# When GpSimd splits and offsets, and where a four-layer kernel puts its filler matmuls

**Profiler page.** The page is one execution under the profiler, slowest core; times in us unless marked ns, Lnnn a source line. Parts: engine busy times, 40 slices in busy tenths (PEclk is TensorE's granted clock), DMA queues, the critical chain, the costliest instruction groups (busy, mean ns, idle before and its releaser), DMA issues.

```text
span 483.8 us, 8176 instructions
## 1 busy us (share of the span) xinstructions
PE 438.0 (91%) x2857; PEld 323.3 (67%) x2857; DVE 317.2 (66%) x760; ACT 238.6 (49%) x443; POOL 109.3 (23%) x166
## 2 busy tenths in 40 slices
PE   8879999999999999998999888899997797999566
PEld 4758889999999999777999665464543343444225
DVE  3737787777777777657433876631569764176995
ACT  3656767777677776445344222254337124413722
POOL 4660007124040000125150451600002220010400
PEclk9989999999999999979999997999999998999979
DMA  6959700000000000000000000000000000000001
GB/s 162 267 148 105 45 1 2 0 0 0 0 0 0 0 1 1 0 1 1 1 1 0 0 1 0 2 1 1 1 0 1 1 1 0 1 2 0 0 1 45
DMA packets 29086, 9.66 MB, mean 20 GB/s; under 512 B 18015, under 2 KB 28545, under 8 KB 29057
## 3 DMA queue, kind: packets, MB, share of 16 engines
q1 hardware_dynamic: 27804, 8.66, 10.7%
q10 hardware_dynamic: 1253, 0.61, 0.4%
HBM read 8.74 MB, written 0.52 MB: 19 GB/s over the span
## 4 chain that ended last, share of the span: by engine, by line
PE 67%; DVE 20%; ACT 5%; issue 3%; DMA 2%; SPq 1%; POOL 1%; DVEq 0%; ACTq 0%; POOLq 0%
PE bank L896 6%; PE bank L501 6%; PE bank L503 6%; PE bank L502 6%; PE bank L1037 6%; PE bank L886 5%; PE bank L885 5%; PE bank L496 4%; PE bank L917 3%; PE bank L1229 3%; PE bank L1234 2%; PE bank L1208 2%; DVE unit_max L1868 2%; DVE max L2089 2%; DVE hT L2265 2%
## 5 line engine op out<-in xcount | busy, mean ns | idle before, releaser
L496 PE MATMUL bank<-ones 128*128 128x512 f32 (+1 forms) x142 | 69.7, 622 | 3.1 <-POOL ident L572 1.8
L1838 DVE TENSOR_TENSOR probT_lo<-bank,probT_hi 128x512 fp32r<-128x512 f32 (+1 forms) x80 | 55.1, 689 | 23.7 <-ACT probT_hi L1513 23.6
L1513 ACT ACTIVATE probT_hi<-bank 128x512 fp32r<-128x512 f32 (+1 forms) x80 | 47.6, 595 | 42.6 <-PE bank L896 42.6
L1831 DVE TENSOR_REDUCE neg_max<-bank 128x1 f32<-128x589 f32 x64 | 49.2, 768 | 20.2 <-PE bank L886 18.9
L1504 ACT ACTIVATE shared<-bank,neg_max 128x589 f32<-128x589 f32 x64 | 48.0, 749 | 6.7 <-DVE neg_max L1831 6.7
L660 POOL TENSOR_TENSOR rstd<-var_eps,minus_half 128x4 f32<-128x4 f32 x14 | 14.7, 1049 | 159.1 <-DVE var_eps L1785 159.1
L896 PE MATMUL bank<-ident,shared 128*128 128x128 f32 (+1 forms) x320 | 48.0, 272 | 0.4 <-ACT shared L1504 0.4
L496 PEld LDWEIGHTS bank<-ones 128*128 128x128 f32 x142 | 26.8, 206 | 27.3 <-issue 23.9
L896 PEld LDWEIGHTS bank<-ident,shared 128*128 128x128 f32 (+1 forms) x320 | 39.8, 142 | 2.7 <-ACT shared L1504 0.6
L2089 DVE TENSOR_REDUCE max<-bank 128x8 f32<-128x616 f32 x32 | 24.0, 794 | 17.1 <-PE bank L1163 17.0
L2011 DVE SCALAR_TENSOR_TENSOR x_residual<-bank,gate,x_residual 128x128 f32<-128x128 f32 x64 | 17.9, 345 | 22.3 <-PE bank L1037 22.3
(11 more groups left out here) (381 smaller groups left out, 1005.3 us busy)
## 6 DMA issues: line engine op xcount, KB each, us to landing
shared<-in_mask_Bx16xSxS_bk SPq DMA_DIRECT2D x8, 154.0 KB, 7.9
shared<-in_L_xattn_Wkv SPq DMA_DIRECT2D x8, 128.0 KB, 4.6
w<-in_L_ffn_W SPq DMA_DIRECT2D x1, 1024.0 KB
shared<-in_L_xattn_Wq SPq DMA_DIRECT2D x4, 128.0 KB, 5.4
x_residual<-in_x ACTq DMA_DIRECT2D x2, 256.0 KB, 5.4
shared<-in_L_xattn_Wo SPq DMA_DIRECT2D x4, 128.0 KB, 5.3
out_x<-x_residual SPq DMA_DIRECT2D x1, 256.0 KB, 2.3
out_x<-x_residual SPq DMA_DIRECT2D x2, 128.0 KB, 1.8
```

What stands on the lines that cost most here:

```text
L496: nc.tensor.matmul(bank[:, at, 0:blocks * P].rearrange("p (n m) -> p n m", n=blocks), ones[:], ones[:].unsqueeze(1).to_broadcast([P, block ...
L1513: nc.scalar.activation(probT[HI][0:n, SLOT[c], :], bank[0:n, PT_BANK[b][c], :], ACT.Copy)\
L1831: nc.vector.tensor_reduce(neg_max[:, b, i:i + 1], scores0(i), AX.X, ALU.max, negate=True)\
L1838: nc.vector.tensor_tensor(probT[LO][0:n, SLOT[c], :], bank[0:n, PT_BANK[b][c], :], probT[HI][0:n, SLOT[c], :].bitcast(F32), ALU.subtract). ...
```

**Old kernel.**

| what | us |
|---|---|
| time, median of 3 runs (lowest to highest) | 482.29 (479.91 to 489.06) |
| profiled execution: its own time, and its span | 485.79, 483.8 |
| PE busy; DVE busy; ACT busy; POOL busy | 438.0 (91%); 317.2 (66%); 238.6 (49%); 109.3 (23%) |
| 46 to 200, the heads of layer 0: PE busy; granted clock | 152.67 of 154; 1.00 |
| 24 to 30, before them: PE busy; granted clock | 4.66 of 6; 0.72 |
| 394 to 408, layer 3's scores: PE busy; granted clock | 9.94 of 14; 1.00 |
| 408 to 413, behind them: PE busy; granted clock | 4.89 of 5; 0.66 |
| DVE's norm of four tiles, first and second batch (L1805, at 15.15 and 18.16) | 1.15 and 2.51 |
| POOL's split of the first batch (L612 and L614) | 18.30 to 20.32 |
| POOL's two offsets of `up` (L805, from 457.15) | 2.91 |

**Reference program.**

```
x = x + L0_xattn(ctx, layernorm(x), ...)      # 8 heads, softmax over 512 + 77 keys
x = x + L0_ffn(layernorm(x), ...)             # 8 experts, top 2
x = x + L1_xattn(layernorm(x), ctx, ...)
x = x + L1_ffn(layernorm(x), ...)
x = x + L2_xattn(layernorm(x), ctx, ctx, mask, ...)
x = x + L2_ffn(layernorm(x), ...)             # 8-bit quantised, silu
x = x + L3_xattn(layernorm(x), ctx, ctx, ...) # as L2_xattn, without the mask
x = x + L3_ffn(layernorm(x), ...)

def L3_ffn(x, w_gate, w_up, w_down):          # act_qdq: scale = max|x| / 32767, round, clip, times scale
    x = act_qdq(x)
    up = act_qdq(x @ lpbq_dequant(w_up).T)
    gate = act_qdq(x @ lpbq_dequant(w_gate).T)
    gate = act_qdq(gate * fixed_qdq_u16(sigmoid(gate)))
    return act_qdq(gate * up) @ lpbq_dequant(w_down).T
```

**Patch.** Four edits. POOL waits for both batches of DVE's norm before it splits the first batch of values. The wait for all splits moves from before the first scores to the first values product, and the filler (two products of 512 columns before, two of 384 now, into another bank) comes directly behind the first query product, ahead of the other waits. In layer 3 the filler before the scores of tiles 2 to 7 has 256 columns instead of 512. In the last net POOL offsets the second batch of `up` only after DVE has made the maximum of the gated batches (the sixth `pmax`).

```diff
             for b in range(B):
                 c = slice(TPB * b, TPB * (b + 1))
-                pool.wait_ge(xn_ok, TPB * (b + 1))
+                pool.wait_ge(xn_ok, NT)
                 split_values([part[:, c, :] for part in kv_lat], xn[:, c, :], 2 * b + 1)
...
             for b in range(B):
                 pool.wait_ge(up_rounded, b + 1)
+                if b:
+                    pool.wait_ge(pmax_ok, 6)
                 u = val[:, :, b, :]
                 nc.gpsimd.tensor_scalar(u, u, -RNE, 1.0, ALU.add, ALU.mult).then_inc(up_int_ok, 1)
...
                 if c == 0:
                     wait_from(pe, u_ok, u)
+                if c == 0 and isinstance(u, int) and u == 0:
+                    pe.wait_ge(kv_lat_ok, 2 * (B + 1))
...
             query(0, 0)
 
+            keep_warm(2, 2, 3)
             pe.wait_ge(kvT_lo_ok[1], 1)
             pe.wait_ge(cT_lo_ok, 1)
-            pe.wait_ge(kv_lat_ok, 2 * (B + 1))
             pe.wait_ge(pad_ok, 2)
             pe.wait_ge(vcol_ok, 5)
-            keep_warm(5, 2)
             run_heads(pe, step)
...
                     if n == 1 and t > 1:
-                        keep_warm(at, 1)
+                        keep_warm(at, 1, 2)
```

**Outcome.** Faster: a run takes 0.59% less time than it did.

The changed kernel takes 480.21 us (median of 21 runs), the kernel before 482.3 us (median of 21): a ratio of 0.9941, with a 95% interval of 0.9912 to 0.9969. That is 2.8 us less (1.5 to 4.2). The ratio leaves out a kernel's slow runs, those over 1.5% above its fastest (four of the changed kernel's, one of 617.41 us among them, and two of the kernel before), while the medians of all runs lie 2.1 us apart. The profiled execution of the changed kernel took 483.39 us, with a span of 481.2.

What follows compares the result with a forecast made beforehand. Three places, each bound by something else, with the heads PE-bound: 2.2 + 0.1 + 0.8 - 0.7 + 0.9 = 3.3 us off 482.29, so 479.0 us, range 474.8 to 483.0.

Steps and rivals of the forecast that it cites:

- The start of the heads: First scores of the heads: they wait for the query alone, not for POOL's splits and the filler; 2.2 us less.
- The shift should pass through: Heads behind the first maximum: PE-bound (152.7 of 154 us busy), so the 2.2 us won at their start should be kept.
- DVE's freed norm: Start of the heads: DVE's second norm loses POOL's interference (2.51 towards 1.15 us), but ACT's copies stand behind; 0.1 us less.
- Layer 3's filler: Layer 3's scores: halving a filler saves about 0.43 us; one counted from tile 5 on, 0.4 us earlier; 0.8 us less.
- clock charge: Layer 3's scores: the clock, which fell behind this stretch already, is charged at 0.7 us against the filler's gain.
- the rival of some 485 us: From about 394 us: thinner filler lets the clock fall, some 6 us lost, kernel about 485 us; no separate chance given.
- The last net: Last layer: POOL's second offset, moved behind the maximum, no longer slows DVE's product (2.89 for 1.76 us); 0.9 us less.

**Why the prediction was right in its number and wrong in its largest term.**

**Main cause.** The kernel is 2.8 us faster (ratio 0.9941, 0.9912 to 0.9969; 2.1 us by the medians) because of the two later edits. With these alone it measured 0.9951 (0.9911 to 0.9991), 2.4 us less; with the edits at the start alone 1.0029 (0.9987 to 1.0071), no gain. The traces show two shorter stretches in both kernels that have these edits, and in none of the six without them: layer 3's stretch from the query's low part to the second shift is 20.25 us instead of 21.17 (0.92 less), and the last net's from the gate's scale to the maximum of the gated batches 14.68 instead of 15.84 (1.16 less). Together they are 2.08 us, inside both intervals. How the whole divides between the two edits rests on these stretches, as neither was timed by itself.

**The start of the heads, forecast at 2.2 us: wrong.** The prediction read the start from one profiled execution, in which POOL's splits ended at 25.50 us, the filler behind them ran at the lower clock until about 27.7, and the first maximum came 4.30 us after the start of the query's low part. The rows were read correctly, but that execution was not like the others: the norm's weights were used at 14.35 us in it and at 10.90 to 12.24 in five others. In a kernel with the old start and the two later edits, the splits ended at 22.80, the filler at 25.25, and the first maximum came after 1.87 us, as soon as with the new start (1.93). There was nothing to win. With the transfers of the norm's weights issued later, the old start took 2.67 us there and the new one 1.94, so that the new start gains 0.73 us at this place; but the old start still came to the end of the heads 1.04 us earlier (first statistics behind them at 200.65 against 201.69 us); the clock was at 0.60 from 34 to 38 us with the new start and at 1.00 with the old. How many executions start late is not known.

**"The shift should pass through" the PE-bound heads: not so where it could be followed.** With the start alone changed, the heads behind the first maximum took 173.75 us against 172.04 in the profiled execution before, with a granted clock of 0.64 from 34 to 38 us where the other had 1.00. This isn't the work of the edits at the start: the kernel with the old start and the later edits shows the same 173.76 us and 0.65. The profiled execution before had its fall earlier (0.57 from 26 to 30 us), ahead of the first maximum, where its filler took 3.03 us instead of the 1.96 at full clock. That PE is the limit from 46 us on doesn't mean that an earlier start is kept: the clock in between differed.

**DVE's freed norm, forecast at 0.1 us: the reason was right.** The second norm did lose its disturbance: with the norm's weights issued later it took 1.11 us when POOL split behind it and 2.50 when POOL split beside it. But ACT's copies and PE's transposes stand behind it, and the first query product started only 0.3 us earlier there (23.18 against 23.50). That this is worth anything to the kernel isn't shown.

**Layer 3's filler, forecast at 0.8 less a clock charge of 0.7: the first right, the charge wrong.** The prediction said that from tile 5 on a loop of ACT's 1.94 us and PE's 1.42 sets the pace, so that of three narrower fillers only one counts. It is so: the maxima of tiles 5 to 7 follow each other at 3.36 and 3.35 us (3.35 and 3.34 before), one filler gave 0.44 (tile 4 to tile 5 in 4.00 us instead of 4.44), and 0.50 came before, as the first four maxima now stand back to back. The charge for the clock was not paid: from 394 to 408 us it was granted at 0.98 with the narrow filler, 1.00 before, so the rival of some 485 us, in which the thinner filler lets the clock fall from 394 us on, didn't come either. Behind this stretch it fell in both, to 0.66 (408 to 413 us) before and 0.71 after.

**The last net, forecast at 0.9 us: right, a little small.** DVE's product of the second batch, with both inputs in on-chip memory (SBUF), took 2.89 us beside POOL's offset in all six kernels with the old order and takes 1.75 in both with the new; the maximum beside POOL's first offset took 1.75 in both. All 1.16 us are kept to the end: from the maximum to the last addition it is 17.61 us before and 17.60 after, although POOL's second offset now runs beside the scalar operations. The Trainium skill's page "SBUF — State Buffer", section "Who interferes with whom", states that a DVE instruction with two SBUF inputs contends with a GpSimd instruction that reads SBUF, and that `tensor_reduce` doesn't on this chip; both agree with these durations.

So the sum of 3.3 us came out near the measured 2.8 by luck: a term of 2.2 that wasn't there stood against a charge of 0.7 that wasn't paid and later terms that were a little small. The measurement's own interval covers what is left between 2.08 and 2.8. A part of it may be the clock: in the kernel with the later edits alone, the sums and averages behind layer 3's second shift ran at full clock (1.07 us for eight products, against 1.80 with the start alone), and the stretch from that shift to half of the last net's gate scale took 38.11 us, against 39.76 to 39.82 in the seven other kernels traced. The shortest times are in keeping with this: 476.29 us for the changed kernel against 479.91 before, 3.6 less. Whether the narrow filler makes such executions more frequent stays open.

**What to carry to other kernels.**

Before an idle stretch is costed, see whether it stands in a second execution: the 4.30 us at a place fed by transfers was 1.87 us in another execution with the same start. The profiled execution's total time doesn't tell: the one before took 3.5 us more than its kernel's median and had the stall, the changed kernel's took 3.2 more than its own and had none. A contention between two engines that shows the same duration in every trace (2.89 against 1.75 us) is the safer gain, and here, where the work behind waits for the result, all of it was kept to the end. Where fillers stand in a loop that another engine paces, count only those outside the loop.

**What the runs showed that was not expected.**

The clock falls at other places from kernel to kernel although the work is the same: from 200 to 240 us it was granted at 0.74 and 0.83 (two halves) in the changed kernel's execution and at 0.83 and 1.00 before, while from 280 to 320 us it was 1.00 after and 0.91 before. The stretch from the first statistics behind the heads to layer 3's query took 184.47 us before, 187.67 in the changed kernel and 182.80 with the later edits alone, though no edit lies in it. Such shifts are as large as the effect looked for; stretches between two rows, compared over several kernels, separated what the ends of the traces could not. And PE's idle of 2.32 us ahead of the scores, without any filler, did not slow the first score product, though the clock stood at 0.66 from 26 to 30 us right behind it.
